# Edge softmax: the segment maximum from scans without a carry

## The chip, the cores and the metric

The kernel runs on one core of one Trainium2 chip. The metric is the device time of one execution in microseconds: 2660.19 us, the median of three runs (2659.74 to 2663.95). A core has TensorE (PE, matrix products and transposes), VectorE (DVE), ScalarE (ACT), GpSimd (POOL, here the issuer of gathers) and SyncE (SP, the issuer of plain DMAs). Each works through its own queue in order; they meet at semaphores.

## The reference

One layer over a graph with 6250 nodes of 256 features and 100000 edges sorted by destination: a transformer convolution with 4 heads of 64, a linear attention block, and a mixture of 8 experts with 2 chosen per node. The change touches the softmax of the convolution alone:

```
alpha = sum(q[dst] * k[src], -1) / sqrt(64)          # 100000 x 4
m     = segment_max(alpha, dst)
ex    = exp(alpha - m[dst])
out   = segment_sum(ex * v[src], dst) / (segment_sum(ex, dst) + 1e-16)
```

## The kernel before, in words

`build` (L2062) runs node_phase (projections), step_tables, edge_phase, dense_phase, expert_phase and combine_phase one behind the other. Only edge_phase (L804) changes.

**Tiling.** Edges are taken in steps of EG = 256 (two sets j of 128). A step holds edges of one tile of P = 125 destination nodes. SPC = 8 steps make a chunk, and there are NCH = 55 chunks. A chunk's scores form a tile [128 edges, 4 heads, 17 columns]: 16 columns are (step, j), the 17th holds NEG = -2^100. R = 4 x 17 = 68.

**A step's work.** POOL gathers the k and v rows of the source nodes into kv, a ring of RING = 3 chunks (L898), as soon as the weighting three chunks back has freed the place. DVE compares destinations with node numbers into ohT (L931). PE multiplies the tile's queries with it (query_rows, L1116). DVE multiplies with the keys (L939) and sums per head (L945): the score. Once a chunk's exponentials are there, ACT scales the values by them, eight instructions a step (weight, L1062), DVE makes the one-hot oh (L923), PE sums over edges with it (sum_step, L1126), and DVE adds to the node's slot (add_step, L960).

**The softmax of a chunk.** PE turns scores and marks so that 68 rows of 128 edges lie along the free dimension (L1139, L1141; scoreT and marksP in PSUM); ACT copies the marks to marksT and sums each row of them (mark_sum, L1077). A mark is NEG where an edge begins (f = 0) or ends (f = 1) a segment, else 0. A scan with state = max(mark + state, score) is a running maximum that starts anew at each mark. A segment can go over several rows, so a row needs the carry of its neighbour: DVE scans each row without a carry (fwd, L967), PE turns the rows' ends and mark sums into one row on one partition (L1149), DVE scans this row (L981), PE turns the result back as a column of carries (L1154), and DVE scans again from the carry (L987). The same follows backward: scan (L990), row starts turned (L1158), row scan (L996), carries (L1162), second scan (L1002). The result is each edge's segment maximum; the scores less it (L1006) go through exp on ACT (softmax_exp, L1083), are turned back by PE (exp_back, L1173) and copied by ACT (softmax_kept, L1087). A segment that goes over from the chunk before has its slot rescaled: fix (L1011, L1014), exp (L1091), less one (rescale_row, L1019), spread over nodes by a product (L1188), plus one (rescale_col, L1023), times the slot (L955).

**The order.** Each engine's body runs through chunks k; for each of the steps s = 0 to 7 it does the scoring of chunk k + 1 (`nxt`; the last step of a chunk's scoring falls into step 0 of its own), one stage of the softmax of chunk k, and weighting, sum and add of chunk k - 1 (`prv`). The order is written out by hand, in `body` of each engine:

```
add = prv.step(s - 3)      # DVE: adds are three steps behind the count, one-hots one
weight(*prv.step(s - 1))   # ACT
sum_step(*prv.step(s - 2)) # PE
```

`k.step(s)` with s under 0 or over 7 is a step of the neighbouring chunk. The first and last chunks are unrolled; between them a hardware loop runs with three chunks in its body (chunk_bodies, L618), so each engine jumps back once every three chunks. Softmax stages on DVE stand in steps 2 to 7, on PE in 1 and 3 to 7, on ACT in 0 and 1.

Of the kernel before, what the change touches and what calls it, by code (L numbers as in the profile page):

```python
# [20 lines left out]
ALU = mybir.AluOpType  # L21
# [32 lines left out]
SPC = 8  # L54
# [749 lines left out]
def edge_phase(nc, c, st, kv_d):  # L804
# [6 lines left out]
    with ExitStack() as ctx:  # L811
# [6 lines left out]
        def sem(name):  # L818
# [11 lines left out]
        mark_sum = sb("mark_sum", [R, 2])  # L830
        fwd = sb("fwd", [R, EP])
# [11 lines left out]
        pS, pX = ps("pS"), ps("pX")  # L843
# [3 lines left out]
        rows3 = pR[:, 0:3 * R].rearrange("p (a r) -> p a r", a=3)  # L847
        rowb = pR[:, 3 * R:4 * R]
        rowm = pR[:, 4 * R:5 * R]
        exT = pX[0:EP, 0:R]  # L850
        cinT = [pS[0:R, 500 + k:501 + k] for k in range(2)]
# [7 lines left out]
                 "marks_set", "marks", "scoreT", "marksT", "fwd_own", "ends", "fwd_rows", "fwd_carry", "bwd_own",  # L859
                 "starts", "bwd_rows", "bwd_carry", "segmax", "shifted", "exped", "maxrow", "exT", "ex",  # L860
# [52 lines left out]
        def _(dve):  # L913
# [3 lines left out]
            dve.memset(score[:, :, :, T:TD], NEG)  # L917
            dve.wait_ge(S["link"], cnt.at)
# [44 lines left out]
            def softmax_stage(k, s):  # L963
                if s == 2:

                    dve.wait_ge(S["marksT"], k.c + 1)
                    dve.tensor_tensor_scan(fwd[:, :], marksT[:, 0, :], scoreT, NEG, ALU.add, ALU.max  # L967
                                           ).then_inc(S["fwd_own"], 1)
                if s == 3:
# [4 lines left out]
                    dve.tensor_copy(row[:, RF0:RB0 + 1, 1:R + 1], rows3).then_inc(S["fwd_rows"], 1)  # L974
                    dve.wait_ge(S["fwd_rows"], 3 * k.c + 1)
                    if k.within(1, NCH):
                        dve.tensor_copy(row[:, RF1, 0:R:TD], row[:, RFO, T:R + 1:TD]).then_inc(S["fwd_rows"], 1)
                    else:
                        dve.memset(row[:, RF1, 0:R:TD], NEG).then_inc(S["fwd_rows"], 1)
                    dve.wait_ge(S["fwd_rows"], 3 * k.c + 2)  # L980
                    dve.tensor_tensor_scan(row[:, RFO, 0:R + 1], row[:, RF0, 0:R + 1], row[:, RF1, 0:R + 1], NEG,  # L981
                                           ALU.add, ALU.max).then_inc(S["fwd_rows"], 1)
                if s == 4:
                    dve.wait_ge(S["fwd_carry"], k.c + 1)
                    dve.tensor_copy(carry_in[:, 0:1], cinT[0]).then_inc(S["segmax"], 1)
                    dve.wait_ge(S["segmax"], 4 * k.c + 1)
                    dve.tensor_tensor_scan(fwd[:, :], marksT[:, 0, :], scoreT, carry_in[:, 0:1], ALU.add, ALU.max  # L987
                                           ).then_inc(S["segmax"], 1)
                    dve.wait_ge(S["segmax"], 4 * k.c + 2)
                    dve.tensor_tensor_scan(bwd[:, ::-1], marksT[:, 1, ::-1], fwd[:, ::-1], NEG, ALU.add, ALU.max  # L990
                                           ).then_inc(S["bwd_own"], 1)
                if s == 5:
                    dve.wait_ge(S["starts"], k.c + 1)
                    dve.tensor_copy(row[:, RB1, 1:R + 1], rowb).then_inc(S["bwd_rows"], 1)
                    dve.wait_ge(S["bwd_rows"], 2 * k.c + 1)
                    dve.tensor_tensor_scan(row[:, RBO, 1:R + 1][:, ::-1], row[:, RB0, 1:R + 1][:, ::-1],  # L996
                                           row[:, RB1, 1:R + 1][:, ::-1], NEG, ALU.add, ALU.max).then_inc(S["bwd_rows"], 1)
# [55 lines left out]
        def _(act):  # L1053
# [39 lines left out]
            def body(k):  # L1093
                nxt, prv = k.plus(1), k.plus(-1)
# [14 lines left out]
        def _(pe):  # L1109
# [22 lines left out]
            def softmax_stage(k, s):  # L1132
                if s == 1:
# [6 lines left out]
                    for f in range(2):  # L1140
                        m = pe.transpose(marksP[:, f, :], marks[:, f, :, :].rearrange("p h t -> p (h t)"),  # L1141
                                         c.ident[0:EP, 0:EP])
# [957 lines left out]
```

## Time and profile before

| | |
|---|---|
| median of 3 runs | 2660.19 us |
| profiled execution | 2666.08 us, span 2664.4 us |
| PE busy | 2142.3 us (80% of the span) |
| DVE busy | 2032.5 us (76%) |
| POOL busy | 1431.5 us (54%) |
| ACT busy | 1312.1 us (49%) |
| HBM | 146 GB/s over the span |

Busy shares are means over six phases that follow one another. The edge phase goes from the first row of its DVE setup at 415.61 us to its last add at 1737.08 us. A timeline row gives start and duration; where the next row of the same engine starts before the end of one, the two overlap in the engine's pipeline. "idle before" names what released the engine; "issue" stands for nothing that the profile shows.

### The profile page before, as it was taken

To read this page: it belongs to the slowest core of one execution; us is meant where nothing else is said; L and a number is where in the kernel's file an instruction comes from. 1 tells how busy PE (TensorE), PEld (TensorE's weight loads), DVE (VectorE), ACT (ScalarE), POOL (GpSimd) and SP (SyncE) were. 2 spreads that over 40 slices of the span, in tenths; PEclk is the share of its full clock that TensorE was granted. 3 is DMA by queue.
4 is the path that set the end of the run, shared out by engine and by line. 5 is a ranking of instruction groups with operands and counts; after the bars stand their busy time and mean duration, and the time that the engine had idled before them with its cause. 6 is when DMAs were issued, how large, how long until landed. Compare 5 with 4: busy or idle time off the path is not lost. (4 is left out here: it accounts for less than half of the span.)

```text
span 2664.4 us, 50606 instructions
## 1 busy us (share of the span) xinstructions
PE 2142.3 (80%) x8980; PEld 1466.5 (55%) x8981; DVE 2032.5 (76%) x6136; ACT 1312.1 (49%) x4776; POOL 1431.5 (54%) x1564
## 2 busy tenths in 40 slices
PE   8999956788878888888788888758999997488880
PEld 3444533555555555555555555447888886366660
DVE  5766435999999999999999999827888887344446
ACT  1222300777767777777777777823444443122220
POOL 2333005776667666666666667215777777244440
PEclk9999977999999999999999999979999998699995
DMA  3333105777777777777777777252221222233339
GB/s 123 120 118 118 44 26 177 231 221 202 206 207 199 206 203 202 203 201 199 205 204 202 201 198 216 65 160 70 62 76 59 78 65 60 71 97 93 97 85 294
DMA packets 204146, 390.40 MB, mean 147 GB/s; under 512 B 49421, under 2 KB 121373, under 8 KB 203985
## 3 DMA queue, kind: packets, MB, share of 16 engines
q0 software_dynamic: 97024, 259.51, 35.3%
q1 hardware_dynamic: 97882, 121.40, 14.0%
q10 hardware_dynamic: 9079, 7.96, 0.9%
q14 instruction: 136, 1.11, 0.1%
q8 instruction: 25, 0.41, 0.1%
HBM read 326.99 MB, written 61.11 MB: 146 GB/s over the span
## 5 line engine op out<-in xcount | busy, mean ns | idle before, releaser
L898 POOL DMA_INDIRECT e_kv<-kv_rows,e_idx x880 | 869.5, 988 | 399.8 <-issue 244.2
L1062 ACT ACTIVATE e_wv<-e_kv,e_ex 128x65 f32<-128x65 f32 x3520 | 872.3, 337 | 139.1 <-PE e_pa L1126 135.9
L1116 PE MATMUL e_pq<-slots,e_ohT 125*128 x1760 | 510.7, 415 | 81.4 <-DVE e_ohT L931 59.3
L1126 PE MATMUL e_pa<-e_wv,e_oh 128*125 128x260 f32 x1760 | 502.7, 409 | 14.1 <-ACT e_wv L1062 5.4
L1116 PEld LDWEIGHTS e_pq<-slots,e_ohT 125*128 125x128 f32 x1760 | 318.1, 198 | 245.9 <-issue 211.8
L939 DVE TENSOR_TENSOR e_prod<-e_pq,e_kv 128x512 f32<-128x512 f32 x440 | 294.8, 670 | 76.4 <-issue 57.6
L1126 PEld LDWEIGHTS e_pa<-e_wv,e_oh 128*125 128x125 f32 x1760 | 302.8, 192 | 83.3 <-issue 21.0
L945 DVE TENSOR_REDUCE e_score<-e_prod 128x8 f32<-128x512 f32 x440 | 297.1, 675 | 4.4 <-issue 1.4
L1825 POOL DMA_INDIRECT expert_rows<-m_y,m_dest x108 | 127.8, 1183 | 192.8 <-DVE m_y L1907 185.9
L960 DVE SCALAR_TENSOR_TENSOR slots<-slots,e_keep,e_pa 125x260 f32 x440 | 208.7, 474 | 13.4 <-PE e_pa L1126 7.2
L1679 PE MATMUL d_pffn<-d_W,d_fT 128*125 128x256 f32 x800 | 188.4, 384 | 0.0
L923 DVE TENSOR_TENSOR e_oh<-iota,e_row 128x250 f32<-128x250 f32 x440 | 177.8, 404 | 3.4 <-issue 2.9
L1705 PE MATMUL d_ph<-d_hT,d_W 128*128 128x250 f32 x800 | 173.1, 373 | 0.0
L1679 PEld LDWEIGHTS d_pffn<-d_W,d_fT 128*125 128x125 f32 x800 | 148.4, 190 | 20.5
L931 DVE TENSOR_SCALAR e_ohT<-e_rb,lane 125x256 f32<-125x256 bf16 x440 | 154.8, 352 | 4.9 <-DMA e_rb<-step_rows 4.9
L1705 PEld LDWEIGHTS d_ph<-d_hT,d_W 128*128 128x128 f32 x800 | 142.4, 189 | 26.9
L1360 POOL DMA_INDIRECT token_rows<-d_tok,d_idx x100 | 127.4, 1274 | 28.9 <-issue 25.7
L1635 ACT ACTIVATE d_fT<-d_ph,d_bf 128x250 f32<-128x250 f32 x200 | 94.0, 470 | 90.8 <-PE d_ph L1705 90.8
L1894 DVE TENSOR_TENSOR m_hid<-m_pu,x_be 125x256 f32<-125x256 f32 x108 | 45.9, 425 | 112.3 <-PE m_pu L1972 41.7
L1941 ACT ACTIVATE m_hid<-m_hid 125x256 f32<-125x256 f32 x108 | 45.0, 417 | 170.4 <-DVE m_hid L1894 170.4
L447 POOL TENSOR_TENSOR n_qm<-n_eq,n_hm 125x256 f32<-125x256 f32 x50 | 30.8, 617 | 178.1 <-DMA mixq_rows<-n_qm 107.1
L1972 PE MATMUL m_pu<-x_We,m_tkT 128*125 x432 | 119.5, 400 | 0.3 <-issue 0.3
(286 smaller groups left out, 3260.7 us busy)
## 6 DMA issues: line engine op xcount, KB each, us to landing
e_rb<-step_rows SPq DMA_DIRECT2D x55, 512.0 KB, 5.6
e_kv<-kv_rows,e_idx POOLq DMA_INDIRECT x880, 3.8
m_tk<-token_rows SPq DMA_DIRECT2D x108, 126.0 KB
kv_rows<-n_kv SPq DMA_DIRECT2D x50, 252.0 KB
f_ya<-expert_rows SPq DMA_DIRECT2D x25, 448.0 KB
n_xt<-in_x_dram SPq DMA_DIRECT2D x25, 250.0 KB
skip_rows<-n_s SPq DMA_DIRECT2D x50, 125.0 KB
mixq_rows<-n_qm SPq DMA_DIRECT2D x50, 125.0 KB
```

What stands on the lines that cost most here:

```text
L898: pool.indirect_dma_start(out=kv[:, k.ring, s, j, :], out_offset=None, in_=kv_d[:, :], in_offset=bass.IndirectOffsetOnAxis(ap=idx[:, k.rin ...
L923: dve.tensor_tensor(oh[:, s % OR, :, :], c.iota[0:EP, 0:P].unsqueeze(1).broadcast_to([EP, 2, P]), st.row[:, ds((k.c * SPC + s) * 2, 2)].un ...
L931: dve.tensor_scalar(ohT[:, s % OR, :, :], rb[0:P, k.ring, s, :].rearrange("p (j e) -> p j e", j=2), c.lane[0:P, 0:1], None, ALU.is_equal). ...
L939: dve.tensor_tensor(prod[:, :, :], pq[s % 2][0:EP, :].rearrange("p (j d) -> p j d", j=2), kv[:, k.ring, s, :, 0:D], ALU.mult).then_inc(S[" ...
L945: dve.tensor_reduce(score[:, k.ring, :, 2 * s:2 * s + 2].rearrange("p h j -> p j h"), prod[:, :, :].rearrange("p j (h d) -> p j h d", h=H) ...
L960: dve.scalar_tensor_tensor(slot, slot, st.keep[:, ds(q, 1)], pa[s % 2][0:P, 0:SLOT], ALU.mult, ALU.add).then_inc(S["added"], 1)
L1062: m = act.activation(w4[:, j, h, :], kv[:, k.ring, s, j, D + h * VH:D + (h + 1) * VH], ACT.Copy, scale=ex[:, k.ring, h, 2 * s + j:2 * s + ...
L1116: m = pe.matmul(pq[s % 2][0:EP, j * D:(j + 1) * D], ohT[:, s % OR, j, :], c.slots[:, ds(n + 1, 1), 0:D].rearrange("p a d -> p (a d)"), sta ...
L1126: m = pe.matmul(pa[s % 2][0:P, 0:SLOT], oh[:, s % OR, j, :], wv[:, k.place(s), j, :], start=j == 0, stop=j == 1)
L1679: x = pe.matmul(pffn[0:P, t * D:(t + 1) * D], fT[:, f, t * P:(t + 1) * P], W2[:, f, :], start=f == 0, stop=f == NF - 1)
L1705: x = pe.matmul(ph[f % 2][:, 0:2 * P], W1[:, cc, f * 128:(f + 1) * 128], hT[:, cc, :], start=cc == 0, stop=cc == KC - 1)
L1825: pool.indirect_dma_start(out=xp.y_d[:, :], out_offset=bass.IndirectOffsetOnAxis(ap=dest[:, t.place(TU):t.place(TU) + 1], axis=0), in_=y[: ...
```

## The change

The second forward scan goes, and so does the second backward scan. The two first scans run directly one behind the other, without carries. Row ends, row starts and both mark sums are turned at once (four transposes into rows4), both row scans follow, and both carries are turned back together. What a carry adds to an edge is the carry plus the sum of the marks between row start (or end) and that edge, and these sums are made on PE as products of the marks with two triangles of ones (upto, set once); DVE takes the maximum of sum + carry and the scan by one scalar_tensor_tensor each. The subtraction stands in step 4 and not 6, and exp in step 5 and not 7. One-hots, weights, sums and adds stand one step sooner, and so do the rescale steps.

```diff
@@ tiles and names @@
+        upto = sb("upto", [EP, 2, EP])
-        pS, pX = ps("pS"), ps("pX")
+        pS, pX, pM = ps("pS"), ps("pX"), ps("pM")
+        sums = [pM[0:R, f * EP:(f + 1) * EP] for f in range(2)]
-        rows3 = pR[:, 0:3 * R].rearrange("p (a r) -> p a r", a=3)
-        rowb = pR[:, 3 * R:4 * R]
+        rows4 = pR[:, 0:4 * R].rearrange("p (a r) -> p a r", a=4)
-        cinT = [pS[0:R, 500 + k:501 + k] for k in range(2)]
+        cinT = pS[0:R, 500:502]
@@ VectorE, once @@
+            for f, op in enumerate((ALU.is_ge, ALU.is_le)):
+                dve.tensor_scalar(upto[:, f, :], c.iota[0:EP, 0:EP], c.lane[0:EP, 0:1], None, op).then_inc(S["upto"], 1)
@@ VectorE softmax_stage @@
                 if s == 2:
...
+                    dve.wait_ge(S["fwd_own"], k.c + 1)
+                    dve.tensor_tensor_scan(bwd[:, ::-1], marksT[:, 1, ::-1], fwd[:, ::-1], NEG, ALU.add, ALU.max
+                                           ).then_inc(S["bwd_own"], 1)
                 if s == 3:
-                    dve.tensor_copy(row[:, RF0:RB0 + 1, 1:R + 1], rows3).then_inc(S["fwd_rows"], 1)
+                    dve.tensor_copy(row[:, RF0:RB1 + 1, 1:R + 1], rows4).then_inc(S["fwd_rows"], 1)
...
+                    dve.tensor_tensor_scan(row[:, RBO, 1:R + 1][:, ::-1], row[:, RB0, 1:R + 1][:, ::-1],
+                                           row[:, RB1, 1:R + 1][:, ::-1], NEG, ALU.add, ALU.max).then_inc(S["bwd_rows"], 1)
                     dve.wait_ge(S["fwd_rows"], 3 * k.c + 2)
...
                 if s == 4:
-                    dve.wait_ge(S["fwd_carry"], k.c + 1)
-                    dve.tensor_copy(carry_in[:, 0:1], cinT[0]).then_inc(S["segmax"], 1)
...
-                    dve.tensor_tensor_scan(fwd[:, :], marksT[:, 0, :], scoreT, carry_in[:, 0:1], ALU.add, ALU.max
-                                           ).then_inc(S["segmax"], 1)
...
-                    dve.tensor_tensor_scan(bwd[:, ::-1], marksT[:, 1, ::-1], fwd[:, ::-1], NEG, ALU.add, ALU.max
-                                           ).then_inc(S["bwd_own"], 1)
-                if s == 5:
-                    dve.wait_ge(S["starts"], k.c + 1)
-                    dve.tensor_copy(row[:, RB1, 1:R + 1], rowb).then_inc(S["bwd_rows"], 1)
...
-                if s == 6:
-                    dve.wait_ge(S["bwd_carry"], k.c + 1)
-                    dve.tensor_copy(carry_in[:, 1:2], cinT[1]).then_inc(S["segmax"], 1)
-                    dve.wait_ge(S["segmax"], 4 * k.c + 3)
-                    dve.tensor_tensor_scan(bwd[:, ::-1], marksT[:, 1, ::-1], fwd[:, ::-1], carry_in[:, 1:2],
-                                           ALU.add, ALU.max).then_inc(S["segmax"], 1)
-                    dve.wait_ge(S["segmax"], 4 * k.c + 4)
+                    dve.wait_ge(S["sums"], k.c + 1)
+                    dve.wait_ge(S["carries"], k.c + 1)
+                    dve.tensor_copy(carry_in[:, :], cinT).then_inc(S["segmax"], 1)
+                    for f in range(2):
+                        dve.wait_ge(S["segmax"], 3 * k.c + 1 + f)
+                        dve.scalar_tensor_tensor(bwd[:, :], sums[f], carry_in[:, f:f + 1], bwd[:, :], ALU.add, ALU.max
+                                                 ).then_inc(S["segmax"], 1)
+                    dve.wait_ge(S["segmax"], 3 * k.c + 3)
                     wait(dve, S["exT"], k.c)
                     dve.tensor_tensor(seg[:, :], scoreT, bwd[:, :], ALU.subtract).then_inc(S["shifted"], 1)
-                if s == 7:
+                if s == 6:
@@ VectorE body @@
-                    add = prv.step(s - 3)
-                    if s == 1 and prv.within(1, NCH):
+                    add = prv.step(s - 2)
+                    if s == 0 and prv.within(1, NCH):
                         rescale_row(prv)
-                    if prv.step(s - 1):
-                        onehot(*prv.step(s - 1))
+                    if prv.step(s):
+                        onehot(*prv.step(s))
+                    if s == 2 and prv.within(1, NCH):
+                        rescale_col(prv)
                     if add:
                         add_step(*add, n)
-                    if s == 2 and prv.within(1, NCH):
-                        rescale_col(prv)
@@ ScalarE body @@
-                    if prv.step(s - 1):
-                        weight(*prv.step(s - 1))
-                    if s == SPC - 1 and k.within(0, NCH):
+                    if prv.step(s):
+                        weight(*prv.step(s))
+                    if s == 5 and k.within(0, NCH):
                         softmax_exp(k)
-                    if s == 0 and prv.within(0, NCH):
-                        softmax_kept(prv)
+                    if s == 7 and k.within(0, NCH):
+                        softmax_kept(k)
@@ TensorE softmax_stage @@
                 if s == 1:
...
+                    for f in range(2):
+                        m = pe.matmul(sums[f], marks[:, f, :, :].rearrange("p h t -> p (h t)"), upto[:, f, :],
+                                      start=True, stop=True)
+                    m.then_inc(S["sums"], 1)
                 if s == 3:
-                    pe.wait_ge(S["fwd_own"], k.c + 1)
-                    pe.wait_ge(S["marksT"], k.c + 1)
+                    pe.wait_ge(S["bwd_own"], k.c + 1)
-                    for a, col in enumerate((mark_sum[:, 0:1], fwd[:, EP - 1:EP], mark_sum[:, 1:2])):
+                    for a, col in enumerate((mark_sum[:, 0:1], fwd[:, EP - 1:EP], mark_sum[:, 1:2], bwd[:, 0:1])):
...
                 if s == 4:
+                    pe.wait_ge(S["bwd_rows"], k.c + 1)
                     pe.wait_ge(S["fwd_rows"], 3 * k.c + 3)
-                    pe.transpose(cinT[0], row[:, RFO, 0:R], c.ident[0:1, 0:1]).then_inc(S["fwd_carry"], 1)
+                    pe.transpose(cinT[:, 0:1], row[:, RFO, 0:R], c.ident[0:1, 0:1])
+                    pe.transpose(cinT[:, 1:2], row[:, RBO, 2:R + 2], c.ident[0:1, 0:1]).then_inc(S["carries"], 1)
-                if s == 5:
-                    pe.wait_ge(S["bwd_own"], k.c + 1)
-                    pe.sem_inc(S["turn_go"], 1)
-                    pe.transpose(pR[:, 3 * R:4 * R], bwd[:, 0:1], idR).then_inc(S["starts"], 1)
-                if s == 6:
...
-                    pe.transpose(cinT[1], row[:, RBO, 2:R + 2], c.ident[0:1, 0:1]).then_inc(S["bwd_carry"], 1)
-                if s == 7:
+                if s == 5:
                     pe.wait_ge(S["shifted"], k.c + 1)
...
@@ TensorE body @@
-                    if s == 0 and prv.within(0, NCH):
-                        exp_back(prv)
-                    if s == 2 and prv.within(1, NCH):
+                    if s == 6 and k.within(0, NCH):
+                        exp_back(k)
+                    if s == 1 and prv.within(1, NCH):
...
-                    if prv.step(s - 2):
-                        sum_step(*prv.step(s - 2))
+                    if prv.step(s - 1):
+                        sum_step(*prv.step(s - 1))
```

## Rows read from the trace of the kernel before

**Rows 1.** Busy time of each engine in a stretch: its length, then us busy (instructions).

```profile
core 0: us, PE busy (x) PEld busy (x) DVE busy (x) ACT busy (x) POOL busy (x), PEclk, DMA share, GB/s
800.00:1000.00 200.00, 164.42 (x668) 107.58 (x667) 187.84 (x494) 145.95 (x617) 137.57 (x139) 0.98 0.72 203
```

**Rows 2.** The waits of VectorE, 440 to 1750 us: total, times, longest.

```profile
DVE e_prod L939 <- issue: 57.6, 16, 4.1
DVE e_prod L939 <- DMA e_kv<-kv_rows,e_idx: 8.3, 4, 3.0
...
DVE e_scale L1023 <- PE e_pX L1188: 1.8, 3, 0.6
```

**Rows 3.** Timeline of VectorE, one chunk: start us, duration us, line, operation.

```profile
1035.03 0.14 DVE L1023 TENSOR_SCALAR e_scale<-e_pX 125x4 f32<-125x4 f32 x1
1035.10 0.40 DVE L967 TENSOR_TENSOR_SCAN e_fwd<-e_marksT,e_pS 68x128 f32<-68x128 f32 x1
...
1037.73 0.48 DVE L960 SCALAR_TENSOR_TENSOR slots<-slots,e_keep,e_pa 125x260 f32 x1
1038.13 0.35 DVE L974 COPY e_rows<-e_pS 1x204 f32<-1x204 f32 x1
...
1041.15 0.14 DVE L985 COPY e_carry_in<-e_pS 68x1 f32<-68x1 f32 x1
1041.33 0.48 DVE L987 TENSOR_TENSOR_SCAN e_fwd<-e_marksT,e_carry_in,e_pS 68x128 f32<-68x128 f32 x1
1041.84 0.42 DVE L990 TENSOR_TENSOR_SCAN e_bwd<-e_marksT,e_fwd 68x128 f32<-68x128 f32 x1
1042.18 0.66 DVE L939 TENSOR_TENSOR e_prod<-e_pq,e_kv 128x512 f32<-128x512 f32 x1
...
1044.34 0.21 DVE L994 COPY e_rows<-e_pS 1x68 f32<-1x68 f32 x1
1044.58 0.29 DVE L996 TENSOR_TENSOR_SCAN e_rows<-e_rows 1x68 f32<-1x68 f32 x1
1044.80 0.67 DVE L939 TENSOR_TENSOR e_prod<-e_pq,e_kv 128x512 f32<-128x512 f32 x1
...
1047.17 0.14 DVE L1000 COPY e_carry_in<-e_pS 68x1 f32<-68x1 f32 x1
...
1047.86 0.29 DVE L1006 TENSOR_TENSOR e_seg<-e_pS,e_bwd 68x128 f32<-68x128 f32 x1
1048.07 0.68 DVE L939 TENSOR_TENSOR e_prod<-e_pq,e_kv 128x512 f32<-128x512 f32 x1
...
1052.84 0.15 DVE L1019 TENSOR_SCALAR e_fix<-e_fix 1x4 f32<-1x4 f32 x1
...
1057.26 0.14 DVE L1023 TENSOR_SCALAR e_scale<-e_pX 125x4 f32<-125x4 f32 x1
```

**Rows 4.** The same timeline, the first wait and a turn of the loop.

```profile
473.84 0.69 DVE L939 TENSOR_TENSOR e_prod<-e_pq,e_kv 128x512 f32<-128x512 f32 x1 [3.06 <-issue]
...
1076.48 0.69 DVE L939 TENSOR_TENSOR e_prod<-e_pq,e_kv 128x512 f32<-128x512 f32 x1 [3.83 <-issue]
```

**Rows 5.** Timeline of TensorE, steady state (1051, 1052), after a loop turn (1077, 1079).

```profile
1051.59 1.11 PE L1116 MATMUL e_pq<-slots,e_ohT 125*128 x4
1052.65 0.38 PE L1141 MATMUL e_pS<-ident,e_marks 128*68 128x128 f32 x2
1077.43 2.07 PE L1116 MATMUL e_pq<-slots,e_ohT 125*128 x4 [3.31 <-DVE e_prod L939]
1079.93 1.31 PE L1126 MATMUL e_pa<-e_wv,e_oh 128*125 128x260 f32 x4
```

**Rows 6.** Timeline of ScalarE, the exponentials of a chunk.

```profile
1048.18 0.31 ACT L1083 ACTIVATE e_seg<-e_seg 68x128 f32<-68x128 f32 x1 [2.36 <-DVE e_seg L1006]
```

**Rows 7.** Costliest groups, 500 to 1600 us: count, busy, mean ns, idle before, releasers.

```profile
L898 POOL DMA_INDIRECT e_kv<-kv_rows,e_idx x755 | 746.5, 989 | 354.2 <-issue 209.4 <-ACT e_wv L1062 144.8
```

**Rows 8.** Timeline of ScalarE at the end of the stage.

```profile
1720.24 15.43 ACT L1062 ACTIVATE e_wv<-e_kv,e_ex 128x65 f32<-128x65 f32 x64
```

More of the change, by code:

```diff
@@ L858, in edge_phase @@
         names = ("gather_go", "onehot", "onehotT", "query_rows", "prod", "scored",
-                 "marks_set", "marks", "scoreT", "marksT", "fwd_own", "ends", "fwd_rows", "fwd_carry", "bwd_own",
-                 "starts", "bwd_rows", "bwd_carry", "segmax", "shifted", "exped", "maxrow", "exT", "ex",
+                 "marks_set", "marks", "scoreT", "marksT", "fwd_own", "ends", "fwd_rows", "carries", "bwd_own",
+                 "upto", "sums", "bwd_rows", "segmax", "shifted", "exped", "maxrow", "exT", "ex",
                  "fixarg", "fixexp", "fixrow", "fixcol", "scale", "rescaled", "weighted", "summed", "added", "link", "turn_go")
@@ L992, in softmax_stage @@
-                if s == 5:
-                    dve.wait_ge(S["starts"], k.c + 1)
-                    dve.tensor_copy(row[:, RB1, 1:R + 1], rowb).then_inc(S["bwd_rows"], 1)
-                    dve.wait_ge(S["bwd_rows"], 2 * k.c + 1)
-                    dve.tensor_tensor_scan(row[:, RBO, 1:R + 1][:, ::-1], row[:, RB0, 1:R + 1][:, ::-1],
-                                           row[:, RB1, 1:R + 1][:, ::-1], NEG, ALU.add, ALU.max).then_inc(S["bwd_rows"], 1)
-                if s == 6:
-                    dve.wait_ge(S["bwd_carry"], k.c + 1)
-                    dve.tensor_copy(carry_in[:, 1:2], cinT[1]).then_inc(S["segmax"], 1)
-                    dve.wait_ge(S["segmax"], 4 * k.c + 3)
-                    dve.tensor_tensor_scan(bwd[:, ::-1], marksT[:, 1, ::-1], fwd[:, ::-1], carry_in[:, 1:2],
-                                           ALU.add, ALU.max).then_inc(S["segmax"], 1)
-                    dve.wait_ge(S["segmax"], 4 * k.c + 4)
+                    dve.wait_ge(S["sums"], k.c + 1)
@@ L1093, in body @@
             def body(k):
-                nxt, prv = k.plus(1), k.plus(-1)
+                prv = k.plus(-1)
                 for s in range(SPC):
-                    if prv.step(s - 1):
-                        weight(*prv.step(s - 1))
-                    if s == SPC - 1 and k.within(0, NCH):
+                    if prv.step(s):
+                        weight(*prv.step(s))
+                    if s == 5 and k.within(0, NCH):
                         softmax_exp(k)
-                    if s == 0 and prv.within(0, NCH):
-                        softmax_kept(prv)
+                    if s == 7 and k.within(0, NCH):
+                        softmax_kept(k)
                     if k.within(0, NCH):
@@ L1140, in softmax_stage @@
                     for f in range(2):
-                        m = pe.transpose(marksP[:, f, :], marks[:, f, :, :].rearrange("p h t -> p (h t)"),
-                                         c.ident[0:EP, 0:EP])
+                        flat = marks[:, f, :, :].rearrange("p h t -> p (h t)")
+                        m = pe.transpose(marksP[:, f, :], flat, c.ident[0:EP, 0:EP])
                     m.then_inc(S["scoreT"], 1)
+                    for f in range(2):
+                        m = pe.matmul(sums[f], marks[:, f, :, :].rearrange("p h t -> p (h t)"), upto[:, f, :],
+                                      start=True, stop=True)
+                    m.then_inc(S["sums"], 1)
                 if s == 3:
-                    pe.wait_ge(S["fwd_own"], k.c + 1)
-                    pe.wait_ge(S["marksT"], k.c + 1)
+                    pe.wait_ge(S["bwd_own"], k.c + 1)
                     pe.sem_inc(S["turn_go"], 1)
-                    for a, col in enumerate((mark_sum[:, 0:1], fwd[:, EP - 1:EP], mark_sum[:, 1:2])):
+                    for a, col in enumerate((mark_sum[:, 0:1], fwd[:, EP - 1:EP], mark_sum[:, 1:2], bwd[:, 0:1])):
                         m = pe.transpose(pR[:, a * R:(a + 1) * R], col, idR)
@@ L1151, in softmax_stage @@
                 if s == 4:
+                    pe.wait_ge(S["bwd_rows"], k.c + 1)
                     pe.wait_ge(S["fwd_rows"], 3 * k.c + 3)
                     pe.sem_inc(S["turn_go"], 1)
-                    pe.transpose(cinT[0], row[:, RFO, 0:R], c.ident[0:1, 0:1]).then_inc(S["fwd_carry"], 1)
+                    pe.transpose(cinT[:, 0:1], row[:, RFO, 0:R], c.ident[0:1, 0:1])
+                    pe.transpose(cinT[:, 1:2], row[:, RBO, 2:R + 2], c.ident[0:1, 0:1]).then_inc(S["carries"], 1)
                 if s == 5:
-                    pe.wait_ge(S["bwd_own"], k.c + 1)
-                    pe.sem_inc(S["turn_go"], 1)
-                    pe.transpose(pR[:, 3 * R:4 * R], bwd[:, 0:1], idR).then_inc(S["starts"], 1)
-                if s == 6:
-                    pe.wait_ge(S["bwd_rows"], 2 * k.c + 2)
-                    pe.sem_inc(S["turn_go"], 1)
-                    pe.transpose(cinT[1], row[:, RBO, 2:R + 2], c.ident[0:1, 0:1]).then_inc(S["bwd_carry"], 1)
-                if s == 7:
                     pe.wait_ge(S["shifted"], k.c + 1)
@@ L1191, in body @@
                         softmax_stage(k, s)
-                    if prv.step(s - 2):
-                        sum_step(*prv.step(s - 2))
+                    if prv.step(s - 1):
+                        sum_step(*prv.step(s - 1))
+            pe.wait_ge(S["upto"], 2)
             chunk_bodies(pe, body)
```

2 lines of the change are left out of this document (removed).

## Prediction

> **What bounds the kernel now.** I read the busy time by stretch first. In a stretch of the edge stage VectorE (DVE) is busy 187.8 of 200 us, TensorE (PE) 164.4, ScalarE (ACT) 146.0 and GpSimd (POOL) 137.6 [rows 1]. The edge stage runs from about 415 to 1738 us of the span, half of it; the change touches nothing else. Then the waits of DVE over that stage: the largest by far is "issue" ahead of L939, 57.6 us in 16 places of up to 4.1 us; gathers hold it for 8.3 us in 4 places, the rescale factor for 1.8 us in 3 [rows 2]. Nothing waits for PE or ACT to speak of. The timeline then shows that DVE instructions stand shoulder to shoulder through a chunk: L1023 comes at 1035.03 and again at 1057.26, so a chunk costs 22.2 us [rows 3], and once every three chunks, where the loop over chunks turns, L939 comes 3.83 us late, at 1076.48 [rows 4]. So in this stage the end is the sum of DVE's instructions, plus the loop turns, and a change is worth what it takes from or gives to DVE, as long as the others keep ahead.
>
> **How a DVE instruction is priced.** By start to start, not by its duration. L990 lasts 0.42 us, and the independent L939 behind it starts 0.34 after it: 0.08 less than its duration. L987 lasts 0.48, and L990, which waits for its result, starts 0.51 after it: 0.03 more. So a handover to a dependent instruction costs 0.11 us more than one to an independent one [rows 3]. The Trainium skill ("VectorE: DVE Perf Modes", The DRAIN you can't avoid) says otherwise: between chained DVE operations "the semaphore costs nothing extra". By that rule the 0.11 would not exist; what hangs on it here is small (below), and I go by the rows.
>
> **The change on DVE, per chunk** (steps are s = 0 to 7).
> Removed are three whole blocks [rows 3]:
> - step 4: the carry copy, the second forward scan and the first backward scan, 1041.15 to 1042.18 = 1.03 us
> - step 5: the copy of the row starts and the backward row scan, 1044.34 to 1044.80 = 0.46
> - step 6: the carry copy, the second backward scan and the subtraction, 1047.17 to 1048.07 = 0.90
> Together 2.39 us.
> Added:
> - step 2: the backward scan now follows the forward one: its own 0.34, and the forward scan now has a dependent behind it, +0.11: 0.45
> - step 3: the copy takes 272 elements and not 204. 68 elements take 0.21 (L994), 204 take 0.35 (L974), so +0.07. The backward row scan comes along for 0.22 (1044.58 to 1044.80). It stands between L977 and the forward row scan, which depends on L977, and so takes 0.11 out of that handover: 0.18
> - step 4: one carry copy of two columns, as L985, 0.18; two scalar_tensor_tensor of 68x128 with a chained handover each; the subtraction, 0.21 (1047.86 to 1048.07). The new instruction is in no row at this size. L960 is the same operation, also with one PSUM input and a pointer scalar, 260 columns in 0.48; a column costs 1.0 ns (L1006 has 128 in 0.29, L939 512 in 0.66), so 128 columns make 0.34. From below it is L1006 without a pointer scalar, 0.29; from above, L960 as it stands, 0.48. I take 0.34, as nearest in kind; with +0.03 each, 0.75 for both. The step: 1.14
> - the rescale factor (L1023) moves to directly ahead of L955, which needs it: +0.11
> Together 1.88 us. Net 2.39 - 1.88 = 0.51 us per chunk; with the bounds of the new instruction 0.23 to 0.61. The skill's rule on semaphores would leave 0.40 per chunk, since five chained handovers go and four come.
>
> **How many chunks.** 55 chunks. At the start DVE waits for gathers (8.3 us in 4 places, [rows 2]), and the "issue" wait of 3.06 us at 473.84 [rows 4], in straight code and not at a loop turn, is most likely such a wait too; what is saved in chunk 0 goes into those waits. The last chunk's softmax runs while ACT sets the pace. That leaves 53: 53 x 0.51 = 27.0 us (12 to 32).
>
> **The end of the stage.** At the end ACT weights without a pause: 64 instructions, eight steps, in 15.43 us [rows 8], and DVE waits for it. Everything from the one-hot to the add comes one step sooner against the scoring, so one step of this tail, 1.9 us, goes. The 1.8 us for the rescale factor go as well: PE makes it in step 1 now, DVE takes it in the middle of step 2. Sum: 27.0 + 1.9 + 1.8 = 30.7 us.
>
> **What I cost at nothing, and its cover.**
> - PE gets two real fp32 products of 68 by 128 in step 1, and loses no transpose (eleven a chunk before and after). Two transposes of 128 columns take 0.38; the four records of L1116, which are two fp32 products with 256 columns, take 1.11 [rows 5]. Two products of half the width so come to 0.5 or 0.6, from below 0.38, from above 1.1. PE is idle 18% of the stage, 4 us per chunk [rows 1]. Queued behind them in PE are the summing matmuls of step 0 and the query rows of step 2. PE is at the marks' transposes at 1052.65 [rows 5], 0.2 us before DVE ends step 0 at 1052.84 [rows 3]; with the sums (0.6) and the summing matmuls (1.1) it is done some 2 us after that end. A DVE step without a block takes 2.16 us (1042.18 to 1044.34), and DVE asks for that result late in step 2, 4 us after that end. If this cover is gone, DVE loses what is over 2 us.
> - The transposes of step 3 now wait for the backward scan, 0.45 us later; DVE wants their result at the tail of step 3, over 2 us later. Step 4 likewise. In steps 5 and 6 PE waits for DVE and ACT as it did in 7 and 0, and one wait (the row starts) is gone.
> - ACT does the exponentials after DVE's step 4 and not 6. It waits there as before (2.36 us ahead of L1083 [rows 6]); behind it stand the weightings of steps 6 and 7, 2.0 us each, then the copy of the exponentials, ready about 5 us after the end of DVE's step 4; the first weighting then ends 7 us after it. DVE wants its sum in the middle of step 2, six steps on: 5 x 2.16 + 0.37 + 2 = 13 us after it. The gain of a step in this chain is slack, not time.
> - POOL's gathers wait for the weightings and come one step sooner. POOL needs (746.5 + 209.4) / 755 = 1.27 us each, 20.3 per chunk [rows 7], against 21.7 on DVE after. It still has room, 1.4 us and the loop turn, but it is next in line.
> - Two instructions that set the triangles lie under DVE's first wait, for the step rows.
> - The loop turns, 15 times nearly 4 us, stay: DVE has nothing in its queue there, and the loop body still holds three chunks. I see nothing in the change that moves their price; half a microsecond each either way would be 8 us.
>
> **The sum.** The profiled execution took 2666.1 us at a span of 2664.4. Less 30.7 it would take 2635.4. It lies 5.9 over the median of the runs shown (2660.19), so against the median: 2660.2 - 30.7 = 2629.5.
>
> **The rivals.**
> 1. The new DVE instruction costs as much as its 260-column relative: 0.23 per chunk, 12 + 3.7 = 16 us, 2644. For it: there is no row at this size. Against: the columns price every other DVE form of this stage. Chance 0.08.
> 2. PE after a loop turn is not covered. There the four query matmuls take 2.07 us and not 1.1, and the summing matmuls 1.31 [rows 5]: PE runs slow after its rest, and it now has the rescale product and the sums in the same step, 1 to 1.5 us more at that pace. Counted from where DVE resumes: queries from 0.95 to 3.0, rescale product to 3.4, transposes to 4.2, sums to 5.0, summing to 6.3; DVE wants that sum at 2 x 2.2 + 2.5 = 6.9. The next query rows are ready at 7.4 and wanted at 8.1. If that margin falls short by 0.5 to 1 us at 15 turns, 8 to 15 us come back: 2641. Chance 0.12.
> 3. POOL paces the stage: 20.3 us per chunk plus its waits for ACT. If its waits kept it at today's pace there would be no gain beyond the tail: 2656. Against: its waits (144.8 us, [rows 7]) are waits for buffers that DVE's pace frees, and these come free a step sooner. Chance 0.06.
> 4. Slower: ACT's wait for the exponentials holds its weightings back so far that DVE's adds wait each chunk. It sits between L1083 and the first weighting; it decides once that chain, 7 us, plus PE's sum passes the 13 us that DVE leaves. Its price is one ACT step per chunk, 55 x 2.0 = 110 us, less 31: 2739. Everything in the rows says that 5 us are in hand. A milder form, where PE's waits in steps 3 to 6 and ACT's stall lock together for 0.7 us a chunk, gives 2668. Chance 0.05 for both.
> 5. More than said: the new instruction at its lower bound and a loop turn shorter by a half: 36 + 8 = 44 us, 2617. Chance 0.06.
> My forecast as worked out, 2622 to 2638, holds the rest, 0.63.
>
> **How the numbers follow.** The time is 2630, the likeliest case. The range holds the forecast and rivals 1, 2 and 5, with some room above 1 and 2 in case both come: 2615 to 2650. For this kernel 0.2% is 5.3 us, so faster means under 2654.9: forecast, rivals 1, 2 and 5 make 0.89; of rival 3, which can end on either side of that line, most is "same", as is a little of 4: 0.06; slower 0.05.
>
> **What would show it.** DVE's chunk (L1023 to L1023) at 21.7 us against 22.2; the new scalar_tensor_tensor at 0.34 and the four-row copy at 0.42; DVE's busy time down by about 55 x 0.5 us. PE's new products at 0.5 to 0.6 us with no DVE wait behind them; no wait ahead of the rescale factor; the waits ahead of L939 unchanged in number and size; the tail one ACT step shorter. I am wrong if DVE shows a new wait for PE or ACT that comes once a chunk or once a loop turn, if the new instruction is far from 0.34, or if the loop turns change.

## The result

2625.67 us, median of 4 runs (2621.28 to 2631.26), against 2662.07 for the kernel before beside it: ratio 0.9861, interval 0.9835 to 0.9887, so 37 us less (30 to 44). The profiled execution has a span of 2629.5 us against 2664.4, 34.9 less. The forecast was 30.7 less.

The busy time of the engines in the stretch that [rows 1] shows for before:

```profile
core 0: us, PE busy (x) PEld busy (x) DVE busy (x) ACT busy (x) POOL busy (x), PEclk, DMA share, GB/s
800.00:1000.00 200.00, 164.82 (x711) 114.31 (x711) 186.61 (x479) 149.62 (x637) 133.74 (x140) 0.97 0.73 208
```

DVE is still the full engine. PE and ACT have a little more to do in the same time, because more chunks go through and PE makes the two new products. The waits of DVE, as in [rows 2] (total, times, longest):

```profile
DVE e_fix L1014 <- issue: 35.2, 15, 2.8
...
DVE slots L958 <- DVE e_scale L1018: 11.8, 54, 0.2
DVE e_prod L942 <- DMA e_kv<-kv_rows,e_idx: 10.0, 6, 2.1
```

Two of these were not foreseen. The "issue" wait, once ahead of the product (L939, 57.6 us in 16 places, 54.5 of it in the 15 turns), now stands ahead of the rescale step with which the body begins, and is 35.2 us in 15: the turns of the loop have become cheaper. And the rescaling of the slot (L958) waits 0.22 us for the factor, in 54 chunks.

One chunk of DVE, to lay beside [rows 3] (L1018 was L1023, L958 was L955, L970 was L967, L980 was L974, L942 was L939):

```profile
1041.12 0.15 DVE L1018 TENSOR_SCALAR e_scale<-e_pX 125x4 f32<-125x4 f32 x1
1041.49 0.47 DVE L958 TENSOR_TENSOR slots<-slots,e_scale 125x260 f32 x1 [0.22 <-DVE e_scale L1018]
1042.08 0.48 DVE L963 SCALAR_TENSOR_TENSOR slots<-slots,e_keep,e_pa 125x260 f32 x1
1042.48 0.41 DVE L970 TENSOR_TENSOR_SCAN e_fwd<-e_marksT,e_pS 68x128 f32<-68x128 f32 x1
1042.93 0.42 DVE L973 TENSOR_TENSOR_SCAN e_bwd<-e_marksT,e_fwd 68x128 f32<-68x128 f32 x1
1043.27 0.66 DVE L942 TENSOR_TENSOR e_prod<-e_pq,e_kv 128x512 f32<-128x512 f32 x1
...
1045.43 0.42 DVE L980 COPY e_rows<-e_pS 1x272 f32<-1x272 f32 x1
1045.89 0.37 DVE L983 COPY e_rows<-e_rows 1x4 f32<-1x4 f32 x1
1045.97 0.30 DVE L986 TENSOR_TENSOR_SCAN e_rows<-e_rows 1x68 f32<-1x68 f32 x1
1046.30 0.29 DVE L989 TENSOR_TENSOR_SCAN e_rows<-e_rows 1x69 f32<-1x69 f32 x1
1046.52 0.67 DVE L942 TENSOR_TENSOR e_prod<-e_pq,e_kv 128x512 f32<-128x512 f32 x1
1047.10 0.54 DVE L934 TENSOR_SCALAR e_ohT<-e_rb,lane 125x256 f32<-125x256 bf16 x1
1047.56 0.67 DVE L948 TENSOR_REDUCE e_score<-e_prod 128x8 f32<-128x512 f32 x1
...
1048.87 0.14 DVE L994 COPY e_carry_in<-e_pS 68x2 f32<-68x2 f32 x1
1049.05 0.73 DVE L997 SCALAR_TENSOR_TENSOR e_bwd<-e_pM,e_carry_in,e_bwd 68x128 f32<-68x128 f32 x2
1049.81 0.29 DVE L1001 TENSOR_TENSOR e_seg<-e_pS,e_bwd 68x128 f32<-68x128 f32 x1
```

From 1019.11 (the L1018 before) to 1041.12 it is 22.01 us, against 22.23 before. The new instruction L997 takes 0.73 for two, with 0.76 to the next. L1018 to L958 takes 0.37. In step 3 the small copy L983 lasts 0.37 us, L986 to L989 takes 0.33, and L934 to L948 takes 0.46 where 0.26 is usual.

A turn of the loop, to lay beside [rows 4]:

```profile
1055.62 0.69 DVE L948 TENSOR_REDUCE e_score<-e_prod 128x8 f32<-128x512 f32 x1
1056.22 0.41 DVE L926 TENSOR_TENSOR e_oh<-iota,e_row 128x250 f32<-128x250 f32 x1
1056.55 0.48 DVE L963 SCALAR_TENSOR_TENSOR slots<-slots,e_keep,e_pa 125x260 f32 x1
1059.41 0.20 DVE L1014 TENSOR_SCALAR e_fix<-e_fix 1x4 f32<-1x4 f32 x1 [2.38 <-issue]
1059.72 0.69 DVE L942 TENSOR_TENSOR e_prod<-e_pq,e_kv 128x512 f32<-128x512 f32 x1
```

**The account.** I took the start of the subtraction (L1006, now L1001) in every chunk from the timeline of DVE. Leaving out the first and the last interval there are 52: 37 without a turn and 15 with one. (The loop body runs 16 times, so it is jumped back to 15 times; the expectations below count 16 turns, and 7 in the last experiment where there are 6.)

| | without a turn, mean us | with a turn, mean us | turn over chunk, all 15 |
|---|---|---|---|
| before | 22.17 | 26.31 | 62.1 us |
| after | 21.92 | 24.62 | 40.5 us |

The last add comes at 1701.97 us against 1737.08, 35.1 earlier. Of that, 52 x 0.256 = 13.3 are the chunks, 62.1 - 40.5 = 21.6 the turns, and the two ends make the rest, 0.2. So the total was near the forecast, but not by its sum: the chunks gave half of the 27.0, and the turns gave what I had said I saw no reason for. Counted by the "issue" waits alone the turns give 54.5 - 35.2 = 19.3; part of the other 2.3 is that in the changed kernel step 3 is quick behind 14 of the 15 turns and slow in most other chunks of the loop (see the first experiment), so that the chunk around a turn is a cheap one.

### The profile page after: what moved, and what is told of

Same layout as the page of the kernel before. It is cut to its first block and busy times, and to the rows that moved or that the text cites. A ratio compares the mean times of both kernels' runs of the same rounds, so it can differ in the third digit from the quotient of the medians.

```text
span 2629.5 us, 50611 instructions
## 1 busy us (share of the span) xinstructions
PE 2119.0 (81%) x9200; PEld 1490.8 (57%) x9201; DVE 2009.7 (76%) x6028; ACT 1307.5 (50%) x4776; POOL 1409.2 (54%) x1564
## 5 line engine op out<-in xcount | busy, mean ns | idle before, releaser
L899 POOL DMA_INDIRECT e_kv<-kv_rows,e_idx x880 | 848.4, 964 | 384.0 <-issue 213.1
L1111 PE MATMUL e_pq<-slots,e_ohT 125*128 x1760 | 498.7, 407 | 71.1 <-DVE e_ohT L934 60.5
L1121 PE MATMUL e_pa<-e_wv,e_oh 128*125 128x260 f32 x1760 | 492.4, 403 | 21.7 <-DVE slots L963 12.6
L942 DVE TENSOR_TENSOR e_prod<-e_pq,e_kv 128x512 f32<-128x512 f32 x440 | 297.8, 677 | 24.9 <-DMA e_kv<-kv_rows,e_idx 19.5
L948 DVE TENSOR_REDUCE e_score<-e_prod 128x8 f32<-128x512 f32 x440 | 297.6, 676 | 1.2
L963 DVE SCALAR_TENSOR_TENSOR slots<-slots,e_keep,e_pa 125x260 f32 x440 | 209.5, 476 | 14.3 <-PE e_pa L1121 8.1
L926 DVE TENSOR_TENSOR e_oh<-iota,e_row 128x250 f32<-128x250 f32 x440 | 178.5, 406 | 3.0 <-issue 2.0
L934 DVE TENSOR_SCALAR e_ohT<-e_rb,lane 125x256 f32<-125x256 bf16 x440 | 158.6, 361 | 3.7 <-DMA e_rb<-step_rows 3.7
```

What stands on the lines that cost most here:

```text
L899: pool.indirect_dma_start(out=kv[:, k.ring, s, j, :], out_offset=None, in_=kv_d[:, :], in_offset=bass.IndirectOffsetOnAxis(ap=idx[:, k.rin ...
L926: dve.tensor_tensor(oh[:, s % OR, :, :], c.iota[0:EP, 0:P].unsqueeze(1).broadcast_to([EP, 2, P]), st.row[:, ds((k.c * SPC + s) * 2, 2)].un ...
L934: dve.tensor_scalar(ohT[:, s % OR, :, :], rb[0:P, k.ring, s, :].rearrange("p (j e) -> p j e", j=2), c.lane[0:P, 0:1], None, ALU.is_equal). ...
L942: dve.tensor_tensor(prod[:, :, :], pq[s % 2][0:EP, :].rearrange("p (j d) -> p j d", j=2), kv[:, k.ring, s, :, 0:D], ALU.mult).then_inc(S[" ...
L948: dve.tensor_reduce(score[:, k.ring, :, 2 * s:2 * s + 2].rearrange("p h j -> p j h"), prod[:, :, :].rearrange("p j (h d) -> p j h d", h=H) ...
L963: dve.scalar_tensor_tensor(slot, slot, st.keep[:, ds(q, 1)], pa[s % 2][0:P, 0:SLOT], ALU.mult, ALU.add).then_inc(S["added"], 1)
```

## Experiments

Two questions: why did a chunk give 0.25 and not 0.51 us, and why is a turn cheaper? Theory A on both is the sequencer, the part of an engine that takes instructions from memory, works out addresses and stands at waits while the engine behind it works off what it has been given. Where it is ahead, its time costs nothing; where it has just been released from a wait, its time shows.

**One line moved: the rescale factor earlier in step 2.**

```diff
+                    if s == 2 and prv.within(1, NCH):
+                        rescale_col(prv)
                     if prv.step(s):
                         onehot(*prv.step(s))
-                    if s == 2 and prv.within(1, NCH):
-                        rescale_col(prv)
```

> The changed kernel with one line moved: in step 2 VectorE makes the rescale factor ahead of the one-hot and not directly ahead of the slot's rescaling. In the changed kernel L958 starts 0.37 us after L1018, where a chained handover of the prediction makes 0.18, and the profile shows a wait of 0.22 us ahead of it, 54 times. Theory A (the sequencer can only begin to work out L958's register address when the wait for L1018 is over): with the one-hot in between both are hidden; a chunk drops by 0.25 to 0.30 us, 13 to 16 us in all against the changed kernel. Rival (the 0.37 is the engine's own turnaround on a result just written): one-hot in between hides the chain, 0.11 a chunk or 6 us, and L958 still comes 0.2 late.

Measured: 2602.17 us, ratio to before 0.9772 (0.9753 to 0.9790), 23.5 us less than the changed kernel and more than either theory gave. A chunk without a turn is 21.38 us. Its DVE rows in steps 2 and 3:

```profile
1030.66 0.14 DVE L1018 TENSOR_SCALAR e_scale<-e_pX 125x4 f32<-125x4 f32 x1
1030.73 0.40 DVE L926 TENSOR_TENSOR e_oh<-iota,e_row 128x250 f32<-128x250 f32 x1
1031.06 0.41 DVE L958 TENSOR_TENSOR slots<-slots,e_scale 125x260 f32 x1
...
1034.96 0.42 DVE L980 COPY e_rows<-e_pS 1x272 f32<-1x272 f32 x1
1035.42 0.16 DVE L983 COPY e_rows<-e_rows 1x4 f32<-1x4 f32 x1
1035.50 0.28 DVE L986 TENSOR_TENSOR_SCAN e_rows<-e_rows 1x68 f32<-1x68 f32 x1
1035.71 0.27 DVE L989 TENSOR_TENSOR_SCAN e_rows<-e_rows 1x69 f32<-1x69 f32 x1
1036.48 0.33 DVE L934 TENSOR_SCALAR e_ohT<-e_rb,lane 125x256 f32<-125x256 bf16 x1
1036.74 0.67 DVE L948 TENSOR_REDUCE e_score<-e_prod 128x8 f32<-128x512 f32 x1
```

L1018 costs 0.07, and L958 starts 0.33 behind the one-hot, as if nothing had been in between. So Theory A is right on the 0.30. The trace also has the sequencers' own instructions, marked by a q behind the engine's name. Ahead of L958 there is one that works on registers, in the changed kernel:

```profile
L958 DVEq FUSED_REGOPS  x1: 65/65/65, 1041.4 to 1041.4; - x1
```

There it starts 0.11 us after the end of L1018 and L958 0.11 after that, in the median of 54; in this run it starts just as long after L1018, but the one-hot is running. No run gave L958 a fixed address, so how the 0.30 divides between register and wait was not measured.

The other 0.3 are in step 3: L983 lasts 0.16, L986 to L989 takes 0.21, L934 to L948 takes 0.26. The instructions of step 3 and their order are the same in both kernels, so what slowed them lies in how they meet what runs around them. It is not there in every chunk: this copy lasts over 0.3 us in 30 of 54 chunks of the changed kernel and in 7 of 54 here. What it was is not settled.

**The same factor at the very start of step 2.** 

> The changed kernel with the rescale factor made at the very start of step 2, before the product. Of the 0.65 us per chunk that the first move won, 0.30 are L958's late start and 0.34 lay in step 3 (L986 to L989 and L934 to L948 longer in the looped chunks), which no theory here foresaw. If both come from L958 being handed over directly, a chunk is 21.35 to 21.4 again and step 3 is quick; time 2602 within 4. If the step 3 part hangs on the exact order of instructions, it can be back: 21.7, time about 2615. A third outcome: PE has not made the product yet at the start of step 2 behind a turn, a wait of 0.3 us or more there.

Measured: 2598.97 us, ratio 0.9774 (0.9755 to 0.9794), a chunk of 21.38 us and step 3 quick, no wait for PE. The copy is slow in 3 of 54. The first outcome: both parts go where L958 is no longer handed over directly behind L1018, in either order. But the direct handover is not the whole reason of the slow step 3, since with it 24 of 54 chunks are quick all the same.

**A wait at the end of the loop body.**

```diff
+                if not isinstance(k.c, int) and k.off == RING - 1:
+                    dve.wait_ge(S["added"], prv.c * SPC + SPC - 2)
```

> The changed kernel with one wait more at the end of the loop body: VectorE waits for its own last add before it jumps back. The loop turn lengthened a chunk by some 4.1 us before (26.3 against 22.2) and by 2.5 after (24.5 against 22.0), which is most of what was gained. Theory A (a turn takes a fixed time from the last point at which the sequencer stands; the instructions queued behind that point run meanwhile; before, the body ended in a chained pair and nothing was queued, after it ends in three instructions that are free to run): the turn goes back to about 3.9 us, 16 x 1.4 = 22 us slower than the changed kernel. Rival B (the turn is cheaper because the body now begins with a small instruction with one wait and not with the product that has three): the added wait costs 0.1 us per turn, 2 us in all.

Measured: 2644.71 us, ratio 0.9930 (0.9910 to 0.9950), 19.0 us slower than the changed kernel. Chunks without a turn are as there (21.94), and the turns cost 60.2 us over a chunk, against 40.5. One of them:

```profile
1065.96 0.48 DVE L963 SCALAR_TENSOR_TENSOR slots<-slots,e_keep,e_pa 125x260 f32 x1
1070.09 0.18 DVE L1014 TENSOR_SCALAR e_fix<-e_fix 1x4 f32<-1x4 f32 x1 [3.65 <-issue]
```

From L963 to L1014 it takes 4.13 us here, which is also the median of the 15 turns, and 2.77 in the median of the changed kernel (2.86 in the turn shown above). Nothing differs but that the sequencer may not go to the jump before L963 is done. Rival B would have given 2 us. So most of the cheaper turn, 19.7 of 21.6 us, is queued work: behind the last own wait (L948 for the product) stand L948, L926 and L963, which run while the sequencer jumps; before, the body ended in L1011 and L1014, a pair in which the second waits for the first.

**What a turn waits for.** The traces show it. L624 is the loop; COMPARE_BRANCH is the jump back and FUSED_REGOPS the first instruction of the body behind it. The turn of [rows 4], in the kernel before:

```profile
L624 ACTq COMPARE_BRANCH  x1: 45/45/45, 1070.3 to 1070.3; - x1
L624 ACTq FUSED_REGOPS  x1: 50/50/50, 1070.6 to 1070.6; - x1
L624 PEldq COMPARE_BRANCH  x1: 215/215/215, 1070.6 to 1070.6; - x1
L624 PEldq FUSED_REGOPS  x1: 83/83/83, 1070.9 to 1070.9; - x1
L624 DVEq COMPARE_BRANCH  x1: 62/62/62, 1072.6 to 1072.6; - x1
L624 DVEq FUSED_REGOPS  x1: 74/74/74, 1076.2 to 1076.2; - x1
```

And what the DMA queue for instructions carried from 1072.6 to 1076.2 us (packets, MB, share):

```profile
q14 instruction: 1, 0.01, 0.5%
```

From the jump to the body's first instruction it takes DVE 3.33 us in the median of 15 turns (3.06 to 3.88), but ACT 0.25 and PE 0.27 in the same loop. In each of DVE's 15 gaps one 8 KB packet of instructions is on the way, and the body goes on 1.76 to 1.80 us after that packet starts; in the gaps of ACT and PE there is none. So DVE, after its jump, most likely waits until its code has been fetched again; no run kept the code in place to prove it. In the changed kernel the gap is nearly the same, 3.12 us, with one packet each. What the change moved is what runs meanwhile: the jump comes 0.45 us before the last instruction (L963) even starts, where before it came 0.09 after the start of L1014. With the added wait it comes 0.59 after the start of L963.

**The kernel before with that pair moved ahead of one-hot and add in step 7.** 

> The kernel before with one thing reordered: in step 7 VectorE does the two instructions on the rescale argument (L1011, L1014) ahead of the one-hot and the add, not behind them. No arithmetic changes. Theory A of the loop turn: one-hot and add (0.33 + 0.39 us) now run while the sequencer jumps, and a chained handover at the end goes; a turn drops from about 4.1 to 3.3 us, 16 x 0.8 = 13 us faster than the kernel before, the other chunks as they were. Rival B (first instruction of the body): no change.

Measured: 2657.72 us, ratio 0.9981 (0.9970 to 0.9993), 5 us faster and not 13. Turns cost 61.6 us over a chunk, as before.

```profile
1069.61 0.15 DVE L1014 SCALAR_TENSOR_TENSOR e_fix<-e_marks,e_fix 1x4 f32<-1x4 f32 x1
1069.73 0.42 DVE L923 TENSOR_TENSOR e_oh<-iota,e_row 128x250 f32<-128x250 f32 x1
1070.06 0.48 DVE L960 SCALAR_TENSOR_TENSOR slots<-slots,e_keep,e_pa 125x260 f32 x1
1073.49 0.69 DVE L939 TENSOR_TENSOR e_prod<-e_pq,e_kv 128x512 f32<-128x512 f32 x1 [2.95 <-issue]
```

In the median of 15 turns L1014 to L939 takes 4.39 us here (3.88 in this one) and 3.73 in the kernel before, and from L945 on it is 5.15 against 5.22. The two instructions, 0.72 us of work, were put behind the pair, and L939 came 0.66 later for it. I had counted their run time as cover and the sequencer's time for them as nothing. It has to form register addresses for both, and here it gets no lead: L1014 ahead of them runs 0.15 us, where in the changed kernel L948 runs 0.69. The jump so comes 0.45 us after the start of L1014 and not 0.09, which is 0.36 of the 0.66; the other 0.30 is a longer gap behind the jump (3.63 against 3.33), for which no run shows a reason. The 5 us lie in chunks without a turn (22.06 against 22.17). So queued work covers a turn only beyond what the sequencer itself needs to issue it.

**PE's products run twice** (`for f in (0, 1, 0, 1)`). 

> The changed kernel with both PE products of marks and triangle run twice, the same values again. By the prediction PE has room: a chunk of VectorE unchanged at 22.0 us, time within 2 us of the changed kernel. Rival (PE in step 1 is at its limit, above all behind a loop turn where it runs slow): new waits of VectorE for PE behind each turn, 0.5 to 1 us each, 8 to 16 us slower.

Measured: 2625.07 us, ratio 0.9857 (0.9838 to 0.9876), as the changed kernel; chunks 21.94, turns 42.3 us over a chunk. PE's cover holds even for twice the load. The two products in the changed kernel:

```profile
1037.96 0.60 PE L1140 MATMUL e_pM<-e_upto,e_marks 128*68 128x128 f32 x4
```

**The loop written out** on PE, ACT and DVE, in three kernels, so that no turns are left: before, changed, and changed with the factor earlier.

```diff
-    for c in range(-1, RING):
+    for c in range(-1, NCH + 2):
         body(Chunk(0, c))
-    turns = (NCH - 2 * RING) // RING
-    with eng.Fori(1, turns + 1) as i:
-        for u in range(RING):
-            body(Chunk(i, u))
-    for c in range(RING * (turns + 1), NCH + 2):
-        body(Chunk(0, c))
```

> The kernel before with the loop over chunks written out on PE, ACT and DVE (57 bodies one behind the other, no turn; POOL and SP keep theirs). Theory A: the 16 turns go, 16 x 4.1 = 66 us, and chunks run as the unrolled ones at the ends do now, 21.84 us in place of 22.15, 12 us more: about 2586. Rival (the wait at a turn is not the jump but some three-chunk rhythm of gathers or buffers): the waits stay, time within 10 us of the kernel before. Second rival (long straight code is fetched more slowly than it runs): chunks over 22.5 us.

> The changed kernel written out the same way. With no turns in either, its distance to the written-out kernel before is what the change is worth in instructions and steps alone: chunks of 21.68 against 21.84, 53 x 0.16 = 8 us, and 2 us of tail, so 10 us (0.4%), time about 2576. By the prediction's sum it would be 0.51 a chunk, 27 + 2 = 29 us.

> The changed kernel written out, with the rescale factor made ahead of the one-hot. Theory A: chunks of 21.35 us, as in the run with that one line moved, without its 16 turns of 3.0 us: 2602 - 48 = 2554. If that distance to the written-out kernel before is 53 x 0.49 + 2 = 28 us or more, the prediction's sum held but for the place of the rescale factor. Rival (fetch of long code): 2575 or more.

| | us | ratio to before | chunk, mean of 52 |
|---|---|---|---|
| before, written out | 2584.71 | 0.9699 (0.9678 to 0.9720) | 21.92 |
| changed, written out | 2573.87 | 0.9652 (0.9632 to 0.9672) | 21.70 |
| changed, factor earlier, written out | 2551.23 | 0.9567 (0.9548 to 0.9587) | 21.32 |

All three came within 3 us of what Theory A gave. Without turns the change is worth 10.8 us, and 33.5 with the factor in its better place; 0.60 us a chunk. The last is the fastest kernel of this case, 4.3% under the kernel before. Its largest waits on DVE in the stage are for gathers at the start and for PE's sums in the last adds:

```profile
DVE e_prod L936 <- DMA e_kv<-kv_rows,e_idx: 7.8, 5, 1.9
DVE slots L957 <- PE e_pa L1115: 7.5, 8, 1.4
```

**Six chunks in the loop body**, factor earlier (`body(Chunk(2 * i, u))` for six u; the body runs 7 times). 

> The changed kernel with the rescale factor made ahead of the one-hot and six chunks in the loop body, so 7 turns and not 16. Theory A (a turn has a fixed price, about 3.0 us in this form, whatever the body's length): 2602 - 9 x 3.0 = 2575. Rival (the price of a turn grows with the length of the body that has to be fetched again): twice the price at half the number, 2600.

Measured: 2582.93 us, ratio 0.9689 (0.9669 to 0.9709), between the two theories. Chunks are at 21.39; six intervals with a turn are 25.72, 4.3 us over a chunk. In the three-chunk form of the same kernel a turn costs 3.05. So a turn is not free of the body's length, but twice the body is far from twice the price. One turn, as above:

```profile
L624 ACTq COMPARE_BRANCH  x1: 45/45/45, 1100.2 to 1100.2; - x1
L624 ACTq FUSED_REGOPS  x1: 50/50/50, 1103.1 to 1103.1; - x1
L624 DVEq COMPARE_BRANCH  x1: 63/63/63, 1101.9 to 1101.9; - x1
L624 DVEq FUSED_REGOPS  x1: 63/63/63, 1106.1 to 1106.1; - x1
```

DVE's gap behind the jump is 4.13 us in the median and was 3.08, which is most of the dearer turn. Three or four instruction packets fall into each such gap and not one, and ACT now waits too: its gap was 0.24 us with 258 instructions in the body and is 2.95 with 513. PE's stays at 0.27, with 942.

## Why the prediction was right, and where it was not

- **DVE bounds the stage: right.** Every kernel here moved by what its DVE rows moved.
- **Prices of the DVE instructions: right.** The new instruction takes 0.347 us in the mean of 110 (forecast 0.34), the four-row copy 0.42 (0.42), the carry copy 0.18 to the next. Rival 1 is out.
- **The chained handover at 0.11: right for the pair of scans, where the next instruction has fixed addresses.** The same forward scan (L967 at 1035.10 in [rows 3]) had this free instruction behind it before, 0.33 us after its start, and now has the backward scan 0.45 after (1042.48 to 1042.93). The row of DVE's timeline of before:

```profile
1035.43 0.65 DVE L939 TENSOR_TENSOR e_prod<-e_pq,e_kv 128x512 f32<-128x512 f32 x1
```

So a dependent instruction does start 0.11 us later than an independent one. The Trainium skill ("VectorE: DVE Perf Modes", The DRAIN you can't avoid) says that a semaphore between chained operations costs nothing extra. That rests on chains with and without semaphores, and these rows compare dependent with independent neighbours: they show the price of the pair, not whether the semaphore makes it. For the sum the measurement decides.
- **"The rescale factor moves to directly ahead of L955, which needs it: +0.11": this term failed.** It measured +0.30 for the handover itself (0.37 in place of 0.07), most likely because L958 has its address in a register that is worked out behind the wait, and another 0.3 in step 3 of most looped chunks came with it. Together they are nearly all of the 0.64 us between 21.38 and the 22.02 of an ordinary looped chunk, which the move by one place took away again. The row was there to see: L955, in the kernel before, takes 0.54 to its dependent L960 at 1037.73 [rows 3], which has a register address too, for a duration of 0.41, so 0.13 over and not 0.03. I priced that handover from a pair of scans.

```profile
1037.19 0.41 DVE L955 TENSOR_TENSOR slots<-slots,e_scale 125x260 f32 x1
```

- **The sum of 0.51: right without that term.** With the factor at 0 and not 0.11 it would have been 0.62; written out, the change with the factor in its better place gives 0.60. In the looped kernels the same difference is 22.17 - 21.38 = 0.79, so the close agreement holds for straight code alone.
- **"The loop turns stay; I see nothing in the change that moves their price": wrong.** By taking the softmax's last pair out of step 7 the change gave the body an end that runs on while the sequencer jumps: 21.6 us, more than the chunks gave. The prediction named a change of the loop turns as a sign of being wrong, and that sign came. The gain filled the hole that the failed term had left, and so the total came out by luck and not by its mechanism.
- **Tail 1.9: wrong; rescale wait 1.8: right, in another place.** The last eight weightings take 15.43 us as in [rows 8] and come behind the last exponentials in both kernels. From the last subtraction to the last add it takes 21.67 us, and 21.57 before; both ends of the stage together gave 0.2 us in the profiled execution. The wait of L1023 for PE is gone, as forecast, but lies in the intervals with a turn and is in their number.
- **PE (rival 2), POOL (rival 3), ACT (rival 4): out.** Twice the products cost nothing. POOL still waits for ACT (159.8 us against 144.8 of [rows 7]), so it has time left, and the kernels with chunks of 21.3 to 21.4 us show that it can go faster:

```profile
L899 POOL DMA_INDIRECT e_kv<-kv_rows,e_idx x782 | 753.4, 963 | 347.0 <-issue 187.2 <-ACT e_wv L1057 159.8
```

What stays open: what lengthens L983 and the gap before L948 in step 3. The loop alone is not it: in the changed kernel written out, the copy lasts over 0.3 us in 43 of 54 chunks, while the gap is over 0.42 in 2 (27 in the looped one). Open too is what the two-steps-sooner placement of the exponentials is worth by itself, which was not tried.

## What to carry to other kernels

Where an engine is full, price its instructions start to start, and price each handover to a dependent instruction by the form of that instruction: one with a register address behind a wait cost 0.2 to 0.3 us over a free one in two pairs here, where one with a fixed address cost 0.11. Put an independent instruction between producer and user; one such line was worth 23 us here. And look at how a loop body ends: a wait of the engine for its own last result ahead of the jump lays the whole turn (4 us here) bare, and writing the loop out was worth 51 to 80 us, more than the change of algorithm. Where an engine is idle behind a jump for "issue", look for its branch and for instruction packets in the trace: ACT's body of 258 instructions turned in 0.25 us and PE's of 942 in 0.27, but DVE's of 450 did not.

## What was not expected of the hardware

- A jump back on VectorE costs 4.0 to 4.1 us with nothing queued and 2.7 to 3.1 with three free instructions; with a body twice as long 4.3. In every one of the 15 turns of the kernel before an 8 KB packet of instructions is fetched behind the jump. PE and ACT jump in the same rhythm and need 0.27 and 0.25 us; only with 513 instructions in its body did ACT need 2.95.
- Straight code of 57 bodies ran at 21.3 us a chunk (factor earlier) and, between 500 and 1600 us, with no "issue" wait on VectorE over 0.32 us in the written-out changed kernels.
- A copy of four elements lasted 0.36 to 0.37 us in 30 of 54 chunks of the changed kernel, and in most chunks 0.16 once one line of the step before it had moved.
